# Moving two shared first-layer pieces, the last shared group and the gate weights in a mixture-of-experts kernel

## The diff under test

Shared first-layer pieces 14 and 15 go behind the units, ahead of the last group's second layer, which is now done in two halves of two tiles in two PSUM banks, each with its own addition on DVE. The exponential function's stand-in for the gates (a tanh on ACT, L542) now stands behind shared piece 13. The DVE steps that turn it into weights (L879 to L885) and the second tanh go into units 8 to 14. The first three steps of the third table go into units 1 to 3, and its other four from units 1 to 4 into units 4 to 7. The addition to the experts' biases (L922) and the first two weight copies go between the third group's choice and its ranking, and the gates' subtraction (L874) between the fourth's.

```diff
@@ -65,6 +65,8 @@
 DONE = (24, 24, 31, 35)
 WEIGH_AT = (30, 32, 36)
 ADD_AT = (34, 35, 38)
+CHOICE_AT = 8
+LATE = 2
 assert all(n <= K * g * TG - (E - 1) for n, (g, _, _) in zip((9, 17), SEGMENTS))
 assert sum(n for _, n, _ in SEGMENTS) == UNITS
 
@@ -204,7 +206,8 @@
         COUNT = [TB[:, GROUPS * GB * E + s * 16:GROUPS * GB * E + s * 16 + E] for s in range(CLASSES)]
         YF = (bank[5], bank[7])
         RH = bank[6]
-        SB = (bank[5], bank[6], bank[7], bank[5])
+        SB = (bank[5], bank[6], bank[7])
+        LAST = (bank[5], bank[6])
         HU = [(bank[0], bank[1]), (bank[5], bank[6]), (bank[7], bank[2])]
 
 
@@ -536,16 +539,15 @@
             take_t2(3)
             shared_silu(4)
             take_router(3)
-            for n in range(5, 10):
+            for n in range(5, IC * GROUPS - LATE):
                 shared_silu(n)
             act.wait_ge(shifted, 1)
             act.activation(rising[:], gates[:], ACT.Tanh, scale=0.5).then_inc(halved, 1)
-            for n in range(10, 12):
-                shared_silu(n)
-            act.wait_ge(wdiff, 1)
-            act.activation(wtmp[:, 1, :], wtmp[:, 0, :], ACT.Tanh, scale=0.25).then_inc(tanhed, 1)
-            for n in range(12, IC * GROUPS):
-                shared_silu(n)
+
+            def choice_tanh():
+                act.wait_ge(wdiff, 1)
+                act.activation(wtmp[:, 1, :], wtmp[:, 0, :], ACT.Tanh, scale=0.25).then_inc(tanhed, 1)
+
             def unit(u, n):
 
                 b = n % RING
@@ -572,12 +574,16 @@
                 unit(u, u)
                 if u + 2 < UNITS:
                     take_x(u + 2)
+                if u == CHOICE_AT + 4:
+                    choice_tanh()
                 for g in range(GROUPS - 1):
                     for part in range(2):
                         if u == WEIGH_AT[g] + part:
                             weigh_first(g, part)
-            for part in range(2):
-                weigh_first(GROUPS - 1, part)
+            weigh_first(GROUPS - 1, 0)
+            for n in range(IC * GROUPS - LATE, IC * GROUPS):
+                shared_silu(n)
+            weigh_first(GROUPS - 1, 1)
 
         @block.vector
         def _(v):
@@ -855,14 +861,6 @@
             tally(0)
             table(0)
             offsets(first_regs, SEG_AT[0], SEGMENTS[0][1])
-            choose(2)
-            put(2)
-            tally(1)
-            choose(3)
-            put(3)
-            tally(2)
-            table(1)
-
             def add_shared(g):
                 v.wait_ge(sh2, g + 1)
                 v.tensor_tensor(acc[:, tiles(g), :], x1[:, tiles(g), :],
@@ -873,16 +871,28 @@
                 top = ranked[:, :, 0:1].broadcast_to([P, TILES, E])
                 v.tensor_tensor(gates[:], ranked[:], top, ALU.subtract).then_inc(shifted, 1)
 
-            def weights_of_choice():
+            def inverse_of_falling():
 
                 v.wait_ge(halved, 1)
                 link(v.tensor_scalar(gates[:], rising[:], -1.0, 1.0, ALU.mult, ALU.add))
                 link(v.reciprocal(gates[:], gates[:]))
+
+            def gates_of_halves():
+
                 link(v.scalar_tensor_tensor(gates[:], rising[:], 1.0, gates[:], ALU.add, ALU.mult))
                 link(v.tensor_reduce(gsum[:], gates[:], AX.X, ALU.add))
+
+            def choice_difference():
+
                 link(v.reciprocal(ginv[:], gsum[:]))
                 link(v.tensor_tensor(wtmp[:, 0, :], gates[:, :, 1], gates[:, :, 0], ALU.subtract))
                 v.tensor_tensor(wtmp[:, 0, :], wtmp[:, 0, :], ginv[:], ALU.mult).then_inc(wdiff, 1)
+
+            def weights_of_choice():
+
+                v.wait_ge(tanhed, 1)
+                v.tensor_scalar(wk[:, 0, :], wtmp[:, 1, :], -0.5, 0.5, ALU.mult, ALU.add)
+                v.tensor_scalar(wk[:, 1, :], wtmp[:, 1, :], 0.5, 0.5, ALU.mult, ALU.add).then_inc(wk_made, 1)
 
             def weigh(k, i, signal):
                 v.scalar_tensor_tensor(acc[:, i, :], yk[k][:, i, :], wk[:, k, i:i + 1], acc[:, i, :],
@@ -916,22 +926,22 @@
                     v.wait_ge(scattered[b], 16 * (u // RESULTS))
                 v.tensor_tensor(ys[:, b, :], YB[:, 0:C], wring[:, u % RING, OB2:], ALU.add).then_inc(ys_made, 1)
 
-            weights_of_gates()
+            choose(2)
             v.wait_ge(ld_ex, 32)
             ex = exw_s[:].rearrange("p (e w) -> p e w", e=E)
             link(v.tensor_tensor(ex[:, :, OB2:], ex[:, :, OB2:], bs2_s[:, None, :].broadcast_to([P, E, C]), ALU.add))
             set_weights(offs[0], 0)
             set_weights(offs[1], 1)
-            weights_of_choice()
+            put(2)
+            tally(1)
+            choose(3)
+            weights_of_gates()
+            put(3)
+            tally(2)
+            table(1)
             add_shared(0)
             offsets(next_regs, SEG_AT[1], SEGMENTS[1][1])
-            list_classes(2)
-            list_rows(2)
-            mark_past(2)
             add_shared(1)
-            v.wait_ge(tanhed, 1)
-            v.tensor_scalar(wk[:, 0, :], wtmp[:, 1, :], -0.5, 0.5, ALU.mult, ALU.add)
-            v.tensor_scalar(wk[:, 1, :], wtmp[:, 1, :], 0.5, 0.5, ALU.mult, ALU.add).then_inc(wk_made, 1)
             add_shared(2)
             take_x(0)
             for u in range(UNITS):
@@ -940,13 +950,27 @@
                 if u:
                     take_y(u - 1)
                 if u == 1:
+                    list_classes(2)
+                elif u == 2:
+                    list_rows(2)
+                elif u == 3:
+                    mark_past(2)
+                elif u == 4:
                     step_experts(2)
-                elif u == 2:
+                elif u == 5:
                     sum_experts(2)
-                elif u == 3:
+                elif u == 6:
                     step_rows(2)
-                elif u == 4:
+                elif u == 7:
                     sum_rows(2)
+                elif u == CHOICE_AT:
+                    inverse_of_falling()
+                elif u == CHOICE_AT + 1:
+                    gates_of_halves()
+                elif u == CHOICE_AT + 2:
+                    choice_difference()
+                elif u == CHOICE_AT + 6:
+                    weights_of_choice()
                 if u + 2 < UNITS and u + 2 >= START_OF[2] and (u + 2 - START_OF[2]) % 4 == 0:
                     n = u + 2 - START_OF[2]
                     offsets(last_regs[n:n + 4], SEG_AT[2] + n, min(4, UNITS - u - 2))
@@ -962,16 +986,30 @@
                         add_first(g)
             take_y(UNITS - 1)
 
-            add_shared(GROUPS - 1)
+            first, second = slice(TILES - TG, TILES - 2), slice(TILES - 2, TILES)
+
+            def shared_of(half):
+                return LAST[half][:, 0:2 * C].rearrange("p (i c) -> p i c", c=C)
+
+            v.wait_ge(ld_last[0], 16)
+            v.wait_ge(weighted, 2 * (GROUPS - 1) + 1)
+            for i in range(TILES - TG, TILES - 2):
+                v.scalar_tensor_tensor(yk[0][:, i, :], yk[1][:, i, :], wk[:, 1, i:i + 1], yk[0][:, i, :],
+                                       ALU.mult, ALU.add).then_inc(added, 1)
+            v.wait_ge(added, TILES - 2)
+            link(v.tensor_tensor(x1[:, first, :], x1[:, first, :], yk[0][:, first, :], ALU.add))
+            v.wait_ge(sh2, GROUPS)
+            v.tensor_tensor(acc[:, first, :], x1[:, first, :], shared_of(0), ALU.add).then_inc(finished, 1)
+
+            v.wait_ge(sh2, GROUPS + 1)
+            v.tensor_tensor(acc[:, second, :], x1[:, second, :], shared_of(1), ALU.add).then_inc(sh_added, 1)
             v.wait_ge(sh_added, GROUPS)
-            for n, first in enumerate(range(TILES - TG, TILES, 2)):
-                v.wait_ge(ld_last[n], 16)
-                for i in (first, first + 1):
-                    weigh(1, i, added)
-                v.wait_ge(weighted, 2 * (GROUPS - 1) + n + 1)
-                v.wait_ge(added, first + 2)
-                pair = slice(first, first + 2)
-                v.tensor_tensor(acc[:, pair, :], acc[:, pair, :], yk[0][:, pair, :], ALU.add).then_inc(finished, 1)
+            v.wait_ge(ld_last[1], 16)
+            for i in range(TILES - 2, TILES):
+                weigh(1, i, added)
+            v.wait_ge(weighted, 2 * GROUPS)
+            v.wait_ge(added, TILES)
+            v.tensor_tensor(acc[:, second, :], acc[:, second, :], yk[0][:, second, :], ALU.add).then_inc(finished, 1)
 
         @block.tensor
         def _(pe):
@@ -1058,6 +1096,8 @@
                 g, c = n // IC, n % IC
                 if n == 0:
                     pe.wait_ge(ld_sh, 32)
+                if n >= IC * GROUPS - LATE:
+                    pe.wait_ge(h_made, IC * UNITS)
                 if n >= 2:
                     pe.wait_ge(sh_act, n - 1)
                 else:
@@ -1073,10 +1113,8 @@
                     pe.wait_ge(x1_made, GROUPS)
                 elif g == 2:
                     pe.wait_ge(routed, GROUPS)
-                elif g == 1:
+                else:
                     pe.wait_ge(h1_made, GROUPS)
```

(19 more changed lines are left out.)

## The computation

```python
x = x + _L0_attn_ref(_layernorm(x), ...)          # x: (2, 1024, 128); a linear recurrence over time
x = x + _L0_ffn_ref(_layernorm(x), ...)
# _L0_ffn_ref, for all 2048 tokens, C = 128, I = 512, E = 8, K = 2:
logits = jax.nn.relu(xf @ Wr1 + br1) @ Wr2 + br2
gates = jax.nn.softmax(logits, axis=-1)
tg, ti = jax.lax.top_k(gates, K)
tg = jax.nn.softmax(tg / K, axis=-1)
out = jax.nn.silu(xf @ Ws1 + bs1) @ Ws2 + bs2      # the shared expert
for e in range(E):
    h = jax.nn.silu(xf @ We1[e] + be1[e]) @ We2[e] + be2[e]
    w = jnp.sum(tg * (ti == e), axis=-1)
    out = out + w[:, None] * h
```

## Where the time went without the edit

| what | before |
|---|---|
| median of 3 runs | 164.66 us (164.26 to 165.07) |
| the profiled execution, and its span | 164.66 us, 162.9 us |
| PE, PEld | 144.3 us (89%), 120.5 us (74%) |
| DVE, ACT, POOL | 117.4 us (72%), 99.3 us (61%), 113.3 us (70%) |
| chain that ended last | PE 66%, DVE 15%, ACT 5%, DMA 5%, POOL 4%, issue 3% |
| granted clock of TensorE, over the span | 0.972 |

### Profiler output for the unedited kernel

The page is one execution under the profiler, slowest core; times in us unless marked ns, Lnnn a source line. Parts: engine busy times, 40 slices in busy tenths (PEclk is TensorE's granted clock), DMA queues, the critical chain, the costliest instruction groups (busy, mean ns, idle before and its releaser), DMA issues.

```text
span 162.9 us, 3553 instructions
## 1 busy us (share of the span) xinstructions
PE 144.3 (89%) x1082; PEld 120.5 (74%) x1082; DVE 117.4 (72%) x400; ACT 99.3 (61%) x326; POOL 113.3 (70%) x132
## 2 busy tenths in 40 slices
PE   6955989899799995499999999999999999999950
PEld 2323758668267763286988999999999999999850
DVE  1999999989775188986598666656666666798333
ACT  3488977462864310334766777776777777988401
POOL 5598999642877777777777677777576767685600
PEclk9999999999999999569999999999999999999997
DMA  3879960400011111721322225242211194055324
GB/s 114 238 221 402 417 268 4 116 0 0 16 53 49 58 58 49 164 70 49 98 66 85 67 84 148 71 128 69 80 50 48 32 331 126 34 166 167 110 83 129
DMA packets 19717, 18.40 MB, mean 113 GB/s; under 512 B 2818, under 2 KB 17410, under 8 KB 19698
## 3 DMA queue, kind: packets, MB, share of 16 engines
q1 hardware_dynamic: 17426, 13.48, 26.9%
q0 software_dynamic: 2272, 4.69, 8.3%
HBM read 11.43 MB, written 6.73 MB: 111 GB/s over the span
## 4 chain that ended last, share of the span: by engine, by line
PE 66%; DVE 15%; ACT 5%; DMA 5%; POOL 4%; issue 3%; SPq 0%; ACTq 0%; POOLq 0%; DVEq 0%
PE bank L1200 19%; PE bank L1211 19%; PE bank L1065 6%; PE bank L1082 6%; PE bank L1000 4%; PE bank L1021 3%; PE bank L1185 3%; DVE wring L904 2%; DMA tt<-y_rows 2%; DMA xs<-in_x 2%; PE bank L1012 2%; PE bank L981 2%; DMA y_rows<-zs,dest_u 1%; DVE bn L594 1%; ACT xr L499 1%
## 5 line engine op out<-in xcount | busy, mean ns | idle before, releaser
L432 POOL DMA_INDIRECT y_rows<-zs,dest_u x39 | 51.2, 1314 | 19.9 <-DVE zs L917 18.7
L555 ACT ACTIVATE he<-bank,wring 128x128 f32<-128x128 f32 x156 | 44.6, 371 | 6.9 <-PE bank L1200 6.9
L1200 PE MATMUL bank<-xgt,wring 128*128 128x128 f32 x312 | 41.7, 277 | 0.2
L1211 PE MATMUL bank<-wring,he 128*128 128x128 f32 x312 | 41.3, 275 | 0.4 <-DVE zs L917 0.4
L426 POOL DMA_INDIRECT sorted_rows<-xr,pos_u x32 | 32.1, 1004 | 9.5 <-issue 9.5
L1200 PEld LDWEIGHTS bank<-xgt,wring 128*128 128x128 f32 x312 | 37.9, 192 | 1.1 <-DVE wring L904 0.9
L1211 PEld LDWEIGHTS bank<-wring,he 128*128 128x128 f32 x312 | 38.0, 192 | 0.6 <-DVE zs L917 0.6
L904 DVE COPY wring<-exw_s 128x1156 f32 x39 | 29.9, 768 | 6.4 <-DVE zs L917 2.5
L917 DVE TENSOR_TENSOR zs<-bank,wring 128x128 f32<-128x128 f32 x39 | 11.3, 291 | 17.1 <-PE bank L1211 17.1
L1065 PE MATMUL bank<-xn2t,shw_s 128*128 128x512 f32 x32 | 18.2, 657 | 4.3 <-ACT hs L469 4.3
L1082 PEld LDWEIGHTS bank<-shw_s,hs 128*128 128x128 f32 x128 | 17.0, 201 | 5.3 <-issue 4.8
(11 more groups left out here) (186 smaller groups left out, 194.2 us busy)
## 6 DMA issues: line engine op xcount, KB each, us to landing
exw_s<-in_exw SPq DMA_DIRECT2D x1, 4112.0 KB, 16.3
xg<-sorted_rows SPq DMA_DIRECT2D x39, 65.0 KB, 2.3
tt<-y_rows SPq DMA_DIRECT2D x3, 512.0 KB, 4.4
xs<-in_x SPq DMA_DIRECT2D x4, 256.0 KB, 3.9
out_x<-xs SPq DMA_DIRECT2D x3, 256.0 KB, 2.3
y_rows<-zs,dest_u POOLq DMA_INDIRECT x39, 2.2
sorted_rows<-pad_rows SPq DMA_DIRECT2D x8, 65.0 KB
shw_s<-in_shw SPq DMA_DIRECT2D x1, 514.0 KB, 5.0
```

What stands on the lines that cost most here:

```text
L432: pool.indirect_dma_start(y_dram, bass.IndirectOffsetOnAxis(dest_u[:, u:u + 1], 0), ys[:, b, :], None).then_inc(scattered[b], 16)
L555: act.activation(he[:, b, c, :], HU[b][c // 2][:, c % 2 * P:c % 2 * P + P], ACT.Silu, bias=wring[:, b, OB1 + c:OB1 + c + 1]).then_inc(h_ma ...
L1200: ins = pe.matmul(HU[b][c // 2][:, c % 2 * P:c % 2 * P + P], wring[:, b, c * P:c * P + P], xgt[:, b, :], start=True, stop=True)
L1211: ins = pe.matmul(YB[:, 0:C], he[:, b, c, :], wring[:, b, OW2 + c * C:OW2 + c * C + C], start=(c == 0), stop=(c == IC - 1))
```

## Measured

Change in run time: -4.1%.

| what | before | after |
|---|---|---|
| median, timed side by side | 164.87 us (164.26 to 165.31, 4 runs) | 158.15 us (156.97 to 158.71, 4 runs) |
| ratio | | 0.9586 (95% interval 0.9515 to 0.9656) |
| the profiled execution, and its span | 164.66 us, 162.9 us | 156.97 us, 155.2 us |
| PE, DVE, ACT, POOL busy | 144.3, 117.4, 99.3, 113.3 us | 142.5, 117.5, 99.2, 109.1 us |
| first layer of the first unit starts | 77.75 us | 69.02 us |

What follows compares the result with a forecast made beforehand. PE was taken to bound the kernel once the units run, at some 1.9 us each. From 164.66, less 8.5 for the earlier start, plus 1.3 for table steps and 0.1 for the tail: 157.6 us, range 156.3 to 159.8.

Steps and rivals of the forecast that it cites:

- PE would go on without the stop: Ahead of the units: PE goes on at 63.13 us instead of 67.42; units start at about 69.3, 8.5 us earlier.
- the tanh moved behind piece 13: On ACT ahead of the units: with the gates' tanh behind piece 13, PE's 4.29 us idle time up to 67.42 goes.
- The sum: Whole kernel: 164.66 - 8.5 for the earlier start + 1.3 for table steps + 0.1 for the tail = 157.6 us.
- the two removed pieces: Shared first-layer work ahead of the units: its removal makes 1.7 us of the 8.5 us earlier start.
- the bias addition and the two copies: On DVE ahead of the ranking: 1.2 + 1.4 us of work fit its 3.18 us wait, so no delay.
- more table steps in the units: On DVE: units stretched by 0.2 to 0.4 us go from four to seven or eight, adding about 1.3 us.
- the tail: After the units: PE's added work ends near 158.9, before the last load releases ACT at 159.56; nothing or 0.1 us added.
- POOL would end its spreads at 84 us: On POOL during the units: the spreads end at 84 us, as before the change.
- its ring of results: On POOL: scatters of about 1.3 us each catch up before the ring of eight results comes round.

## Afterwards

### Why the prediction was right, with one reason that was incomplete

The forecast was 157.6 us, from 156.3 to 159.8, and the kernel takes 158.15.

The main cause of the outcome is a stop of PE ahead of the units that the change takes out. In the kernel before, the gates' subtraction was made early and the rest of the gate work, with the second tanh, was put into the units, so that neither tanh held up PE any more; the shared pieces, the third table, the bias addition and the weight copies stayed where they were. It took 159.64 us (ratio 0.9681, 0.9578 to 0.9785), and the first unit's first layer started at 70.78 us instead of 77.59. Before, ACT stood idle 8.29 us in front of a tanh while shared piece 10 was ready behind it, PE ran out of work for 4.29 us, and it came back at a granted clock of 0.50 (67.4 to 71 us), the lower of its two levels, 1.2 GHz.

The Trainium skill's page "PSUM — Partial Sum Buffer", in "Engine vs sequencer instructions", says that ScalarE's queue is strict first in, first out. The trace agrees: the products of piece 10 started at 58.20 us and took 1.02, and its silu started at 66.70, behind the waiting tanh. The Trainium skill's page "TensorE: Matmul & The Clock Gate", in "What's actually happening", sets an idle state at 1.2 GHz against a busy one at 2.4 GHz, picked by how busy PE has been recently. The trace agrees: eight products of 128 columns took 1.71 us after the idle time and 0.89 us later.

Behind that wait stands a second one, in the timeline of ACT in before (start, time, engine, line, operation, idle before):

```profile
71.68 0.22 ACT L546 ACTIVATE wtmp<-wtmp 128x16 f32<-128x16 f32 x1 [3.73 <-DVE wtmp L885]
```

Step by step:

- That PE would go on without the stop and the units start about 8.5 us earlier, at 69.3: PE did not stop, and they start at 69.02 against 77.75, 8.73 us earlier. The 8.5 are the idle 4.29, the 2.47 that the slow restart cost, and 1.72 of two removed pieces. The step held.
- That this came from the tanh moved behind piece 13: this reason was incomplete. The forecast read one wait, credited one move and did not mention a second wait. With the tanh put back ahead of piece 10 in the changed kernel the time was the same, 158.22 us, since its input is ready at 60.2 us; whether the tanh's move would have been enough for the first wait with the input still late was not run. With only that input made early in the kernel before, the kernel took 165.90 us against 165.43: a second wait, ACT's for the input of the second tanh until 71.43 us, stopped PE for 5.54 us. In the trace of before that wait shows only on ACT, as PE, still busy with slow products, does not stop for it. The start of the units came out right because the change also moves the second tanh and what feeds it. The sum had no term for that wait, and the forecast gave no reason for leaving it out; in this step it was lucky.
- That 1.7 us of it are the two removed pieces: putting them back ahead of the units delayed the first unit by 1.8 us. Held for the start. The kernel then took 159.25 us, about 1 us over the 158.22 of the changed kernel with only the tanh put back, on the same chip, which isn't clear of noise.
- That the bias addition and the two copies fit DVE's 3.18 us wait: the wait shrank to 0.28 and the ranking came at 56.51 instead of 56.62. Held.
- That more table steps in the units cost about 1.3 us: the stretch from the first unit's first layer to the second layer of the last unit but one grew by 0.91 us, from 74.33 to 75.24. Right in kind, somewhat too large.
- That the tail, what follows the second layer of the last unit but one, grows by 0.1 at most: it grew by 0.12, with the second half done 0.34 us ahead of the last load's release of ACT. With the two pieces moved alone, the last group undivided, the tail took 13.05 us instead of 10.82 and the kernel 165.58 us, no gain.
- That POOL would end its spreads at 84 us as before and its ring of results not stall the units: the last spread ended at 85.8 us, 1.8 later, but DVE waited only once, for 0.2 us, until a scatter had landed, and PE never. The second part held, the first did not.
- The sum against the measured time: the forecast took off 7.1 us. The profiled executions differ by 7.7 us, the medians by 6.7. One thing seen in other traces and left out of the sum is a gather that lands late behind two loads of 512 KB, for which PE waited 0.4 to 1.1 us. Whether it explains the rest is open.

### What to carry to other kernels

Where an engine waits in program order for a side result, work behind it that is ready stops too: first ask whether the side result is needed now, and place the wait where its input is long done. A wait that shows is not the only one: before crediting one move, follow each wait on the same queue as if the first were gone, for taking out the first of two bought nothing here (165.90 us against 165.43) and taking out both bought about 6 us (159.64 against 165.98). Work moved into a tail is free only up to what the tail waits for anyway: two pieces moved behind the units with the last group undivided made the tail 2.2 us longer, and with the group cut in two halves, each with its own addition, 0.12 us.

### What the runs showed of the hardware

A stop of PE of 4.29 us cost 6.8 us in all (without it the first unit started 6.81 us earlier), as the first products after it ran at half clock (granted 0.50 from 67.4 to 71 us); after one of 5.54 us the granted clock was 0.54 over the next 3.7 us. Single waits of PE of 0.2 to 0.45 us in the units left the granted clock at 1.00 from 68 to 150 us in after, and so did one of 1.06 us in the trace with the pieces alone (1.00 from 80 to 150 us). Executions of one kernel with the same clock differ by about 1 us: in after 157.65 us at 1.000 and 158.71 at 0.998, while the shortest, 156.97, had 0.988. So the clock is not what tells them apart.
